# Two graph layers: source rows gathered once per edge in aligned groups that add onto the edge features, sums kept in DRAM

### Which function is being tuned?

```python
def _layer(h, efeat, src, dst, W1, b1, W2, b2, W3, b3):
    m = (h[src] + efeat) @ W1 + b1
    score = jnp.sum(h[dst] * m, axis=-1)
    smax = segment_max(score, dst)            # 0 where a node has no edge
    w = jnp.exp(score - smax[dst])
    denom = segment_sum(w, dst)
    wsum = segment_sum(w[:, None] * m, dst)
    neigh = wsum / jnp.maximum(denom, 1e-30)[:, None]
    self_msg = where(deg == 0, h @ W3 + b3, h @ W2 + b2)
    x = self_msg + neigh
    return jnp.where(x >= 0, x, x * NEG_SLOPE)
h = _layer(node_feats, edge_feats, src, dst, W1_l0, ...)
h = _layer(h, edge_feats, src, dst, W1_l1, ...)
x = _layernorm(x + h)
x = _layernorm(x + general_support(x, edge_weight, src, dst))
```

### Which lines change?

The edges are taken in 49 aligned groups of 1024 (128 partitions by eight edges). For each group SyncE loads the indices and the edge features, GpSimd starts eight indirect DMAs of 128 rows that add the source rows onto the loaded features, and SyncE stores the sums to a DRAM array `g`. A block's window of 192 rows is then one load from `g`, after the store of the group that holds the block five further on. The addition on VectorE and the pairs in DRAM fall away; `dst` is read straight from the input. A test that no block's start lies over 512 edges ahead of its node number joins the conditions for this path. Groups use a ring of four slots, windows a ring of 16, and the loops are unrolled by 32 blocks in place of 8.

```diff
+DRIFT = 4
+GT = 8
+GSLOTS = 4
+GROUPS = -(-E // (P * GT))
+WIN = 16
...
-        "pairs": dram("pairs", [EPAD, 2], I32),
+        "g": dram("g", [E, P], F32),
...
+    RING = GSLOTS * GT
+    PUT, GET = 2 * GT - 1, 4 * GT - 2
...
+                def get(first):
+                    p, r = lanes(first), first.slot // GT
+                    if first.exists(RING):
+                        wait_apart(sp, s_put[r], first.dma_count(1))
+                    sp.dma_start(idx[0:p, r, :], edges(src, first).rearrange("(p c) -> p c", c=GT)).then_inc(s_idx[r], 16)
+                    sp.dma_start(eg[0:p, r, :, :], edges(ea, first).rearrange("(p c) f -> p c f", c=GT)).then_inc(s_ea[r], 16)
+                def put(first):
+                    p, r = lanes(first), first.slot // GT
+                    wait_apart(sp, s_hs[r], first.dma_count() * GT)
+                    sp.dma_start(edges(d["g"], first).rearrange("(p c) f -> p c f", c=GT), eg[0:p, r, :, :]).then_inc(s_put[r], 16)
+                def landed(n):
+                    last = n + (DRIFT + 1)
...
+                    wait_apart(sp, s_put[last.slot // GT], last.dma_count())
...
-                    sp.dma_start(rec[:, k, :, :], d["pairs"][bass.ds(start, W), :].rearrange("(p j) t -> p j t", j=2)).then_inc(s_rec[k], 16)
-                    sp.dma_start(ev[:, k, :], ea[bass.ds(start, W), :].rearrange("(p j) f -> p (j f)", j=2)).then_inc(s_ev[k], 16)
+                    sp.dma_start(rec[:, k, :], dst[bass.ds(start, W)].rearrange("(p j) -> p j", j=2)).then_inc(s_rec[k], 16)
+                    landed(n)
+                    sp.dma_start(g[:, v, :], d["g"][bass.ds(start, W), :].rearrange("(p j) f -> p (j f)", j=2)).then_inc(s_win[v], 16)
...
                     rows(n + 4)
+                    for step, ahead in ((put, PUT), (get, GET)):
+                        first = group_at(n, ahead)
+                        if first:
+                            step(first)
                     loads(n + AHEAD)
                     store(n - 8)
...
-                    for j, s in enumerate((s_hsa, s_hsb)):
-                        pool.indirect_dma_start(out=hs[:, k, j * P:(j + 1) * P], out_offset=None, in_=hin,
-                                                in_offset=bass.IndirectOffsetOnAxis(ap=rec[:, k, j, 1:2], axis=0),
-                                                bounds_check=last_row, oob_is_err=False).then_inc(s[k], 16)
+                    wait_apart(pool, s_idx[r], first.dma_count())
+                    wait_apart(pool, s_ea[r], first.dma_count())
+                    for c in range(GT):
+                        pool.indirect_dma_start(out=eg[0:p, r, c, :], out_offset=None, in_=hin,
+                                                in_offset=bass.IndirectOffsetOnAxis(ap=idx[0:p, r, c:c + 1], axis=0),
+                                                bounds_check=last_row, oob_is_err=True, compute_op=ALU.add).then_inc(s_hs[r], 16)
...
-                def add_edges(n):
...
-                    V.tensor_tensor(g[:, k, :], hs[:, k, :], ev[:, k, :], ALU.add).then_inc(s_g, 1)
...
-                    pe.wait_ge(s_g, n.count())
+                    pe.wait_ge(s_win[v], n.dma_count(slots=WIN))
```

More of the change, by code:

```diff
@@ L33 @@
 UN = 8
+DRIFT = 4
+GT = 8
+GSLOTS = 4
+GROUPS = -(-E // (P * GT))
+TAIL = (E - (GROUPS - 1) * P * GT) // GT
+WIN = 16
 HI, LO = 13, 32
@@ L171, in build @@
         for l, (hin, hwide, hout) in enumerate(((x, d["xpad"], d["h1"]), (d["h1"], d["h1"], d["h2"]))):
-            layer(nc, l, hin, hwide, hout, ea, d, tables["dst"], lay[l], consts)
+            layer(nc, l, hin, hwide, hout, src, dst, ea, d, tables["dst"], lay[l], consts)
         tables["src"] = counting_sort(nc, ctx, "src", src, dst, ew, x, d, consts)
@@ L203, in counting_sort @@
         nxt = sb("nxt", [P, KC], I32)
-        pairs = sb("pairs", [P, KC, 2], I32)
         dig_i = sb("dig_i", [P, KC], I32)
@@ L236, in counting_sort @@
         s_digit, s_hmm, s_hist, s_diag, s_total = sem("digit"), sem("hmm"), sem("hist"), sem("diag"), sem("total")
-        s_items, s_itab, s_bc, s_pairs, s_pst = sem("items"), sem("itab"), sem("bc"), sem("pairs"), sem("pst")
+        s_items, s_itab, s_bc = sem("items"), sem("itab"), sem("bc")
         with nc.Block() as block:
@@ L267, in _ @@
                     load(nxt[:, :], key_in[1:E], E - 1)
-                    sp.wait_ge(s_pairs, 1)
-                    sp.dma_start(d["pairs"].rearrange("(p c) t -> p c t", c=KC), pairs[:, :, :]).then_inc(s_pst, 16)
                 else:
@@ L277, in _ @@
                 sp.wait_ge(s_bc, 16)
-                if is_dst:
-                    sp.wait_ge(s_pst, 16)
             @block.tensor
@@ L326, in _ @@
                     link(nc.vector.tensor_tensor(recs[:, :, 2], third[:, :], tmp[:, :], ALU.mult))
-                    link(nc.vector.tensor_copy(pairs[:, :, 0], ints[:, 0, :]))
-                    nc.vector.tensor_copy(pairs[:, :, 1], ints[:, 1, :]).then_inc(s_pairs, 1)
                     link(nc.vector.tensor_tensor(tmp[:, :], nxt[:, :], ints[:, 0, :], ALU.is_lt))
@@ L344, in _ @@
                     link(nc.vector.tensor_tensor(few[:, 2:3], few[:, 2:3], few[:, 3:4], ALU.mult))
-                link(nc.vector.tensor_copy(flag[:, :], few[:, 2:3]))
                 link(nc.vector.tensor_tensor_scan(off[:, :], ones[:, :], counts[:, :], 0.0, ALU.mult, ALU.add))
@@ L351, in _ @@
                 link(nc.vector.tensor_tensor(off[:, :], off[:, :], counts[:, :], ALU.subtract))
+                if is_dst:
+                    link(nc.vector.tensor_tensor(tmp[:, 0:nb], off[:, 0:nb], consts["block_row"][:, 0:nb], ALU.subtract))
+                    link(nc.vector.reduce_max(few[:, 1:2], tmp[:, 0:nb], AX.X))
+                    link(nc.vector.tensor_scalar(few[:, 3:4], few[:, 1:2], float(DRIFT * P), None, ALU.is_le))
+                    link(nc.vector.tensor_tensor(few[:, 2:3], few[:, 2:3], few[:, 3:4], ALU.mult))
+                link(nc.vector.tensor_copy(flag[:, :], few[:, 2:3]))
                 link(nc.vector.tensor_scalar(starts[:, :], off[:, :], float(E - window), None, ALU.min))
@@ L729, in _, with layer @@
                 turns(act, body, 0, GR - KC % GR)
-def layer(nc, l, hin, hwide, hout, ea, d, tab, weights, consts):
+def layer(nc, l, hin, hwide, hout, src, dst, ea, d, tab, weights, consts):
     general_layer(nc, l, hwide, hout, ea, d, tab, weights, consts)
-    fast_layer(nc, l, hin, hout, ea, d, tab, weights, consts)
+    fast_layer(nc, l, hin, hout, src, dst, ea, d, tab, weights, consts)
 def general_layer(nc, l, hin, hout, ea, d, tab, weights, consts):
@@ L997, in fast_turns, with fast_layer @@
         body(Block_(whole - 1, k, ring, total))
-def fast_layer(nc, l, hin, hout, ea, d, tab, weights, consts):
+def fast_layer(nc, l, hin, hout, src, dst, ea, d, tab, weights, consts):
     W1, b1, W2, b2, W3, b3 = weights
@@ L1014, in fast_layer @@
     AHEAD = 6
+    RING = GSLOTS * GT
+    PUT, GET = 2 * GT - 1, 4 * GT - 2
+    LOADED = 4
     ctx = ExitStack()
@@ L1031, in fast_layer @@
         parts = sb("parts", [3, CQ], BF16)
-        rec = sb("rec", [LANES, UN, 2, 2], I32)
+        rec = sb("rec", [LANES, UN, 2], I32)
+        idx = sb("idx", [P, GSLOTS, GT], I32)
+        eg = sb("eg", [P, GSLOTS, GT, P], F32)
         hb = sb("hb", [P, UN, P], F32)
-        hs = sb("hs", [LANES, UN, 2 * P], F32)
-        ev = sb("ev", [LANES, UN, 2 * P], F32)
-        g = sb("g", [LANES, UN, 2 * P], F32)
+        g = sb("g", [LANES, WIN, 2 * P], F32)
         loc = sb("loc", [LANES, UN, 2], F32)
@@ L1054, in fast_layer, with turns, group_at, lanes @@
         s_h, s_st = groups("h"), groups("st")
-        s_rec, s_ev, s_hsa, s_hsb = (ring(n) for n in ("rec", "ev", "hsa", "hsb"))
-        (s_g, s_loc, s_pen, s_T, s_evT, s_A, s_evA, s_S, s_mx, s_M, s_nM, s_exp, s_Wt, s_evW, s_G, s_evG, s_N,
+        s_rec = ring("rec")
+        s_win = [sem(f"win{k}") for k in range(WIN)]
+        s_idx, s_ea, s_hs, s_put = ([sem(f"{n}{k}") for k in range(GSLOTS)] for n in ("idx", "ea", "hs", "put"))
+        (s_loc, s_pen, s_T, s_evT, s_A, s_evA, s_S, s_mx, s_M, s_nM, s_exp, s_Wt, s_evW, s_G, s_evG, s_N,
          s_L, s_inv, s_mix, s_pre, s_sum, s_out) = (
-            sem(n) for n in ("g", "loc", "pen", "T", "evT", "A", "evA", "S", "mx", "M", "nM", "exp", "Wt", "evW", "G",
+            sem(n) for n in ("loc", "pen", "T", "evT", "A", "evA", "S", "mx", "M", "nM", "exp", "Wt", "evW", "G",
                              "evG", "N", "L", "inv", "mix", "pre", "sum", "out"))
+        def turns(eng, body, ahead, behind):
+            fast_turns(eng, body, ahead, behind, RING)
+        def group_at(n, ahead):
+            first = n + ahead
+            return first if first.slot % GT == 0 and first.exists() else None
+        def lanes(first):
+            return TAIL if isinstance(first.q, int) and first.number == (GROUPS - 1) * GT else P
+        def edges(table, first):
+            p = lanes(first)
```

(81 more changed lines are left out.)

### What does the profiler show before the change?

One profiled execution on the slowest core, in us unless ns is written; L12 is line 12 of the kernel. 1 busy time (PEld: TensorE's weight loads), 2 busy tenths in 40 slices (PEclk: granted clock), 3 DMA queues, 4 the chain that ended last, 5 costly groups with the idle time before them and its releaser, 6 DMA issues. The chain is left out here.

```text
span 3798.0 us, 100003 instructions
## 1 busy us (share of the span) xinstructions
PE 2864.0 (75%) x19966; PEld 2244.1 (59%) x19966; DVE 3049.9 (80%) x16718; ACT 1877.2 (49%) x6500; POOL 2654.7 (70%) x2571
## 2 busy tenths in 40 slices
PE   2999999999997999999999953444442655555652
PEld 1788888888885888888888841111111545554542
DVE  5888888888886888888888877988896486777767
ACT  0666666666664666666666621222221234343444
POOL 1777777777765777777777724766675777777772
PEclk9999999999998999999999975555555677677676
DMA  1444444444443444444444414433331335445454
GB/s 43 119 120 124 124 122 124 122 123 121 124 110 99 124 123 123 123 122 123 122 124 122 124 44 167 136 132 113 119 136 45 76 87 122 111 106 123 108 128 111
DMA packets 603059, 433.75 MB, mean 114 GB/s; under 512 B 184100, under 2 KB 561718, under 8 KB 596746
## 3 DMA queue, kind: packets, MB, share of 16 engines
q1 hardware_dynamic: 521482, 314.55, 29.1%
q0 software_dynamic: 81408, 117.58, 13.1%
HBM read 327.36 MB, written 104.47 MB: 114 GB/s over the span
## 5 line engine op out<-in xcount | busy, mean ns | idle before, releaser
L1140 POOL DMA_INDIRECT q_hs<-in_x_dram,q_rec x782 | 808.5, 1034 | 314.3 <-issue 238.0
L1140 POOL DMA_INDIRECT q_hs<-h,q_rec x782 | 809.0, 1034 | 271.0 <-issue 235.7
L1477 POOL DMA_INDIRECT r_xg<-xtab,r_idx x588 | 625.6, 1064 | 206.7 <-issue 163.3
L1638 PE MATMUL r_p<-r_xg,r_A 128*128 128x128 f32 x2352 | 453.3, 368 | 393.4 <-DVE r_A L1513 389.1
L1638 PEld LDWEIGHTS r_p<-r_xg,r_A 128*128 128x128 f32 x2352 | 411.7, 270 | 435.3 <-DVE r_A L1513 403.4
L1262 ACT COPY q_aq<-q_pA 128x388 f32<-128x388 f32 x782 | 377.0, 482 | 546.3 <-PE q_pA L1312 545.0
L524 POOL DMA_INDIRECT src_sorted<-p_rec,p_pos x392 | 404.8, 1033 | 266.9 <-DVE p_rec L582 184.8
L1178 DVE TENSOR_REDUCE q_mx<-q_pS 128x1 f32<-128x192 f32 x782 | 279.6, 358 | 296.5 <-PE q_pS L1322 291.7
L1310 PE MATMUL q_pA<-q_w,q_hgT 128*128 128x260 f32 x1564 | 495.8, 399 | 0.1
L1340 PE MATMUL q_pG<-q_wT,q_g 96*128 96x128 f32 x3128 | 477.8, 275 | 0.4 <-ACT q_sT L1278 0.4
L1255 ACT COPY q_hgT<-q_pT 128x320 f32<-128x320 f32 x782 | 332.5, 425 | 199.6 <-PE q_pT L1302 192.5
(11 more groups left out here) (250 smaller groups left out, 7329.8 us busy)
## 6 DMA issues: line engine op xcount, KB each, us to landing
q_ev<-in_edge_attr_dram SPq DMA_DIRECT2D x782, 96.0 KB
h<-q_o SPq DMA_DIRECT2D x194, 256.0 KB
xtab<-p_a SPq DMA_DIRECT2D x12, 2112.0 KB
q_hb<-in_x_dram SPq DMA_DIRECT2D x97, 256.0 KB
q_hb<-h SPq DMA_DIRECT2D x97, 256.0 KB
p_a<-in_x_dram SPq DMA_DIRECT2D x12, 2048.0 KB
p_b<-h SPq DMA_DIRECT2D x12, 2048.0 KB
r_z<-xtab SPq DMA_DIRECT2D x12, 2048.0 KB
```

Source lines behind the costliest of these rows:

```text
L1140: pool.indirect_dma_start(out=hs[:, k, j * P:(j + 1) * P], out_offset=None, in_=hin, in_offset=bass.IndirectOffsetOnAxis(ap=rec[:, k, j, 1 ...
L1477: pool.indirect_dma_start(out=xg[:, k, j, :], out_offset=None, in_=xtab, in_offset=bass.IndirectOffsetOnAxis(ap=idx[:, k, j:j + 1], axis=0 ...
L1638: last = nc.tensor.matmul(pR[k][:, h * P:(h + 1) * P], A[:, k, j, h * P:(h + 1) * P], xg[:, k, j, 0:P], start=(j == 0), stop=(j == SJ - 1))
```

### How fast was the old version?

| | before |
|---|---|
| time, median of 3 | 3791.49 us (3787.39 to 3794.31) |
| span of the profiled execution | 3798.0 us |
| TensorE matmul busy | 2864.0 us (75%) |
| VectorE busy | 3049.9 us (80%) |
| ScalarE busy | 1877.2 us (49%) |
| GpSimd busy | 2654.7 us (70%) |
| moved by DMA | 433.75 MB, mean 114 GB/s |

### What did the forecast say?

The prediction took TensorE's matmuls to bound the blocks, about 2.68 us each, unchanged. It added 46 us for two layer starts and took off 4 us: 3791 + 46 - 4 = 3833 us, 8 times in 10 between 3750 and 3870.

### What happened to the run time?

New time over old: 1.028, so slower.

The changed kernel took 3900.11 us (median of 4, 3892.18 to 3901.72) against 3792.90 us for the kernel before: a ratio of 1.028, 95% interval 1.0265 to 1.0295. It is 107 us slower. The forecast was 3833 us, with a range of 3750 to 3870, so the result lies 30 us above the range.

The account below looks back on a forecast made before the run.

Parts of the forecast that it names:

- TensorE sets the pace of the blocks: Steady blocks: a block costs TensorE's matmuls, about 2.68 us; work freed on VectorE and GpSimd leaves them as they are.
- the loss lies at the start of each layer: Start of each layer: gathers, a store and a read back of DRAM precede the first window; 46 us in all.
- the size of that start: Start of each layer: first block's data stand at 109 us, not 86, so 23 us per layer.
- Two terms: Layer start: 16 gathers at 0.967 us plus about 0.3 us issue, 20.4 us; landing 2.3 us, read back as much.
- The other term: Layer start, after the gathers: 2.3 us until they have landed and as much for the read back.
- A third term: Layer start, before the gathers: the group's larger load, estimated at 3 us.
- that the loops would give some time back: Whole kernel: pairs no longer built and stored, and fewer loop turns, may give back some 4 us.
- The rival that was named: Blocks: TensorE's busy time hides GpSimd waits; block towards 2.5 us, 133 us won, ending near 3700 us; faster given 0.24.

### Why was the prediction right on the direction and wrong on the size?

- **Held: TensorE sets the pace of the blocks.** It was said that removing VectorE's addition and half of GpSimd's gathers would win nothing in the steady part. In a steady 100 us of the first layer TensorE made 746 matmul records after and 745 before, though VectorE's busy time fell from 86 to 74 us and GpSimd's from 77 to 58 us. Written out without a loop, the changed kernel needed 1072.7 and 1050.8 us for the blocks of its two layers, within 1.2 and 2.5 us of before.
- **Held: the loss lies at the start of each layer.** This is the main cause: from the weights to the first block's transposes it was 8.4 us in either layer and is 44.4 and 43.8 us, +36.0 and +35.4 us, 71 of the 101 us that the layers grew by. GpSimd makes 16 gathers, and sums go out to DRAM and back, before TensorE has a first block, and TensorE stands meanwhile (no matmul from 1210 to 1240 us).
- **Wrong: the size of that start, 23 us per layer forecast, 36 measured.** Two terms were too small. A gather was taken at 0.967 us, the time of one that only writes, of 96 rows; the adding gather of 128 rows takes 1.553 us, so that 16 with their gaps run from 83.0 to 112.7 us, 29.7 us in place of 20.4. With the addition left out of the gathers (1.010 us each) the first block came 8.5 and 8.3 us earlier, which is this term measured. With groups half as large, eight gathers ahead in place of 16, it came 15.5 and 14.6 us earlier. The other term is what follows the gathers: 4.6 us were put down for landing and read back, and it took from 112.7 to 123.5, 10.8 us, since SyncE issues in order the second group's store (at 114.5 us), the fourth group's loads and two windows before the first blocks' own rows, at 120.6 us. This second term is read from the trace; no run moved these transfers. A third term was a little too large: the group's larger load, put at 3 us without a row, brought the first gather from 81.2 to 83.0 us, 1.8 us later. (TensorE's first block had begun at 86.6 us before, not at about 88 as was read; the sum did not use it.)
- **Wrong: that the loops would give some time back.** Fewer loop turns and the pairs that fell away were put down as a gain of some 4 us; the longer loop body costs time at each turn. The changed kernel with its layers written out without a loop lost TensorE's dips at every 32nd block and took 3882.3 us, 18 us less; within the layers it was 24 us. Nor did the pairs give time back: the first layer's weights came at 79.1 us where they had come at 78.2. The kernel before with nothing but its loops unrolled by 32 was 39 us slower (3831.4 us, ratio 1.0104). At a turn of the changed kernel's second layer SyncE issues nothing for 9.3 us (1496.47 to 1505.74) where 3.5 us are usual between the same two transfers, and VectorE stands 2.7 us with nothing to wait for that the trace shows; the output stores then come late and VectorE waits for them, 63 us in all from 1290 to 2200 us and 4.7 us without a loop.
- The Trainium skill, in "Runtime: NRT & Kernel Launch", section "Instruction fetch mechanics", says that instructions are fetched ahead in sequence, and that a taken branch to a target outside the small window held stops the engine until the target has been fetched. The runs agree as far as they go: with the unrolling alone the fetches on queue 14 rose from 140 to 390 packets, and the version without a loop has more of them than the changed kernel on the two instruction queues together (507 for 467) and yet no dips. So it is the turn of the long body that costs and not the amount of code, nor a turn as such, as the kernel before turned every eight blocks at 745 records in 100 us. That the engines stand there for the fetch of instructions is not shown: at these gaps the trace names nothing that they waited for.
- **The rival that was named didn't occur.** It was that TensorE's busy time hides waits for GpSimd, and that a block would fall to 2.5 us. With GpSimd at 58 us of 100, and at 39 us with gathers that don't add, TensorE made 746 and 748 records, and no block got faster.

Together: 71 us of starts, 24 us of loop turns and some 5 us of the rest give the 101 us by which the end of the layers moved; the two profiled executions lie 102 us apart, the medians 107. Why the turns cost 3 us in the first layer and 21 in the second of the changed kernel (against its version without a loop), but 27 and 9 us with the unrolling alone, is not settled.

### What carries over to other kernels?

Work taken off engines that wait for the pacing engine returned nothing here, but whatever is put between the start of a stage and its first tile was paid in full, once per layer: count the operations that stand ahead of the first tile in every in-order queue, not only those the first tile needs. Price an operation of a new kind as unknown, with room above the nearest row. A loop body unrolled further isn't free either: compare the turns of the loop in the timeline before and after.

### What did the runs show of the hardware that was not expected?

- An indirect DMA that adds onto its destination took GpSimd 1.553 us for 128 rows of 512 bytes, the same without the addition 1.010 us, and its queue 155776 packets in place of 57984 for the same bytes.
- SyncE's issuing is a resource like an engine's time. Its waits for finished outputs, which are its slack, were 158.8 us before, between 160 and 1100 us, 33.4 us after, and 100.7 us with the changed kernel's layers written out without a loop. With twice as many group transfers, each half as large and stored later, four blocks took SyncE 12.47 us, 2.1 of them waiting for a store, and it limited the kernel.
- While TensorE stood at the start of the second layer its granted clock read 0.50 (1.2 in place of 2.4 GHz), as it did there in the kernel before, and 0.83 in the first full 10 us of work (1250 to 1260 us), with 61 records where 76 to 79 are usual. The same 10 us of the first layer (130 to 140 us) had 58 records at a clock of 1.00, so the trace shows no time lost to the lower clock here.
